# Attention with a routed FFN on eight cores: the last stage in other buffers, the projection weight fetched at step 908, positions in the statistics table, rotations in parts, a ring of four

## What was changed

The last stage of the routed block gets other places in `FA` and in the buffers of the base rows, so that the projection weight (`wo`) and the block of query block 0 (`ot[0]`) no longer lie over its data. The weight is fetched at step 908, when the second FFN product is done. The rows `zx` and most of `x1` are gathered earlier. The last stage has two halves with empty steps between them, 18 steps in all for 17. Positions come as a column of the statistics table in place of four gathers of their own. A rotation is cut into parts that are issued at the steps behind it, and the routed block's rotations have scratch of their own (`fr`). The ring `pt` has four buffers for six.

```diff
-RING = 6
+RING = 4
-FINAL_STEPS = 17
+FINAL_STEPS = 18
-NCONST = 11
+NCONST = 12
+    fr = sb("fr", [128, 2, 512], F32)
-    bt = sb("bt", [128, 512], F32)
-    bd = sb("bd", [128, 512], F32)
-    bx = sb("bx", [128, 512], F32)
+    bb = sb("bb", [128, 1536], F32)
+    bt, bd, bx = bb[:, 0:512], bb[:, 512:1024], bb[:, 1024:1536]
-    zx = [ff(28 + 4 * k, D) for k in range(4)]
-    zs = [ff(44 + 4 * k, D) for k in range(4)]
+    zx = [ff(20 + 4 * k, D) for k in range(4)]
+    zs = [bb[:, 0:1024], ff(59, D)]
-    wo = fb(0, NP * D).rearrange("p (c o) -> p c o", c=NP)
-    ot = [fb(16 + 8 * j, 7 * 512).rearrange("p (c t) -> p c t", c=7) for j in range(2)]
-    sgt = [ff(32 + 4 * j, D) for j in range(2)]
-    at = [ff(40 + 4 * j, D) for j in range(4)]
+    wo = fb(36, NP * D).rearrange("p (c o) -> p c o", c=NP)
+    ot = [fb(k, 7 * 512).rearrange("p (c t) -> p c t", c=7) for k in (52, 20)]
+    sgt = [ff(4 * j, D) for j in range(2)]
+    at = [ff(k, D) for k in (8, 12, 16, 28)]
...
         def rope(cos, sin, dst, rt=None, ru=None):
+            rest_all()
             b = turn()
...
             e.tensor_copy(r_q, b).then_inc(*t.up(sem["v_turn"]))
-            e.wait_ge(sem["v_turn"], t.k)
+            ropes[0] += 1
+            rt, ru = (dst, r_s) if rt is None else (rt, ru)
+            rest[0] = turned(t.k, cos, sin, dst, rt, ru)
+
+        def turned(copied, cos, sin, dst, rt, ru):
+            e.wait_ge(sem["v_turn"], copied)
             e.stream_shuffle(r_s.bitcast(I32), r_q.bitcast(I32), SHUF).then_inc(*c.up(sem["v_own"]))
-            rt, ru = (dst, r_s) if rt is None else (rt, ru)
             e.tensor_tensor(rt, r_q, cos, ALU.mult).then_inc(*c.up(sem["v_own"]))
-            own()
+            shuffled = c.last
+            yield
+            e.wait_ge(*shuffled)
             e.tensor_tensor(ru, r_s, sin, ALU.mult).then_inc(*c.up(sem["v_own"]))
-            own()
+            rotated = c.last
+            yield
+            e.wait_ge(*rotated)
             e.tensor_tensor(dst, rt, ru, ALU.add).then_inc(sem["v_rope"], 1)
...
             for n in range(GATHER_STEPS):
                 if n == POS_STEP:
-                    e.wait_ge(sem["dPO"], 16 * 4)
-                    e.tensor_copy(posf, posc).then_inc(sem["v_pos"], 1)
+                    e.wait_ge(sem["dST"], 16 * 4)
+                    e.tensor_copy(posf[:, 0:4], stc[:, :, 5]).then_inc(*c.up(sem["v_own"]))
+                    own()
+                    e.transpose(posr, posf).then_inc(sem["v_pos"], 1)
...
-                if fp:
-                    e.wait_ge(sem["a_fex"], 4 * (fp - 1) + 1 + j)
-                rope(fcos, fsin, (fq if j == 0 else fk)[fp % 2], ms[j][:, 0:512], ms[j][:, 512:1024])
+                rope(fcos, fsin, (fq if j == 0 else fk)[fp % 2], fr[:, 0, :], fr[:, 1, :])
...
             e.wait_ge(sem["v_turn"], t.k)
+            AT["w2"] = side.now
             for k in range(4):
                 e.tensor_scalar(x1[:, k, :], x1[:, k, :], stc[:, k, 0:1], None, ALU.mult).then_inc(*c.up(sem["v_own"]))
-            for _ in range(6):
+            for _ in range(2):
                 yield None
...
             for k in range(4):
                 e.wait_ge(sem["a_zt"], k + 1)
-                e.scalar_tensor_tensor(zs[k], zs[k], 1.0, x1[:, k, :], ALU.add, ALU.mult).then_inc(*c.up(sem["v_own"]))
-                own()
+                e.scalar_tensor_tensor(x1[:, k, :], zs[k % 2], 1.0, x1[:, k, :], ALU.add, ALU.mult).then_inc(*c.up(sem["v_own"]))
                 e.tensor_scalar(zt, zx[k], stc[:, k, 1:2], stc[:, k, 2:3], ALU.subtract, ALU.mult).then_inc(*c.up(sem["v_own"]))
...
                 e.tensor_tensor(zx[k], zx[k], zt, ALU.add).then_inc(sem["v_z"], 1)
                 if k < 3:
                     e.wait_ge(sem["v_z"], k + 1)
                 yield None
+                if k == 1:
+                    for _ in range(5):
+                        yield None
...
         for i in range(NS):
...
+            rest_part()
             side.step(i)
...
     def sync_prog(e):
...
+            if i == AT["w2"]:
+                e.wait_ge(sem["p_turn"], TURN[("w2", 3, 1, 3)])
+                e.wait_ge(sem["dPW"], 16)
+                e.dma_start(out=wo, in_=wo_b.rearrange("(c p) o -> p c o", p=128)).then_inc(sem["dWO"], 16)
...
-        e.wait_ge(sem["dZS"], 16 * 8)
         for k in range(4):
             e.wait_ge(sem[f"dO{k}"], 16 * (NU - NQB) // 4)
-        e.wait_ge(sem["dPW"], 16)
-        e.dma_start(out=wo, in_=wo_b.rearrange("(c p) o -> p c o", p=128)).then_inc(sem["dWO"], 16)
         for qb in range(2):
+            if qb:
+                e.wait_ge(sem["dZS"], 16 * 8)
             e.dma_start(out=ot[qb], in_=o_scr[0:7, :, qb * 512:(qb + 1) * 512].rearrange("c p t -> p c t")).then_inc(sem[f"dOT{qb}"], 16)
...
     def gpsimd_prog(e):
...
-        e.memset(posc[:, 3:4], 0).then_inc(*c.up(sem["g_own"]))
         own()
-        for k in range(4):
-            gather(posc[:, k:k + 1], pos_in, k, "dPO")
...
-        e.wait_ge(sem["p_turn"], TURN[("av", NP - 1, 1)])
+        gather(x1[:, 0, :], x_in, 0, "dXB")
+        e.wait_ge(sem["p_turn"], TURN[("av", NP - 2, 0)])
+        gather(x1[:, 1, :], x_in, 1, "dXB")
...
             for hb in range(2):
+                if g == 3 and hb == 0:
+                    e.wait_ge(sem["v_g"], 32)
+                    for k in (1, 2, 3):
+                        gather(zx[k], x_in, k, f"dZX{k}")
+                        e.wait_ge(sem["p_turn"], TURN[("w2", 3, 0, k)])
+                    gather(zx[0], x_in, 0, "dZX0")
...
-        for k in range(4):
-            gather(zx[k], x_in, k, f"dZX{k}")
```

More of the change, by code:

```diff
@@ L205 @@
 ROUND_STEPS = 6
-NCONST = 11
+NCONST = 12
 SEMS = (
     "a_bt a_c a_ex a_fex a_h a_ht a_own a_r a_r1 a_rm a_sin a_th a_zt dA0 dA1 dA2 dA3 dBS dBX "
-    "dC dL1 dL2 dM1 dMK dMT dO0 dO1 dO2 dO3 dOT0 dOT1 dPB dPC dPO dPS dPW dRB dRW dSG0 dSG1 dST dSTW dTB dUA "
[1 row of a table added]
     "dUB dUK0 dUK1 dW10 dW11 dW12 dW13 dW20 dW21 dWD dWO dWS0 dWS1 dX0 dX1 dX2 dX3 dX4 "
@@ L226, in build_program @@
     m_in = ein("m", [8 * S, S // 8])
-    pos_in = ein("pos", [S, 1], I32)
+    pos_in = ein("pos", [128, NT], I32)
     wdq_t = ein("wdq_t", [D, C]); wdkv_t = ein("wdkv_t", [D, C])
@@ L306, in build_program @@
     selh = sb("selh", [128, 32], I32)
-    posc = sb("posc", [128, 4], I32)
-    posf = sb("posf", [128, 4], F32)
+    posi = sb("posi", [128, NT], I32)
+    posf = sb("posf", [128, 32], F32)
+    posr = sb("posr", [128, 32], F32)
     stc = sb("stc", [128, 4, 8], F32)
@@ L820, in own @@
             e.wait_ge(*c.last)
+        rest = [None]
         def rope(cos, sin, dst, rt=None, ru=None):
+            rest_all()
             b = turn()
@@ L828, in rope, with rest_part, rest_all @@
             e.tensor_copy(r_q, b).then_inc(*t.up(sem["v_turn"]))
-            e.wait_ge(sem["v_turn"], t.k)
+            ropes[0] += 1
[3 more added lines that the diff above has]
+            e.wait_ge(sem["v_turn"], copied)
             e.stream_shuffle(r_s.bitcast(I32), r_q.bitcast(I32), SHUF).then_inc(*c.up(sem["v_own"]))
-            rt, ru = (dst, r_s) if rt is None else (rt, ru)
             e.tensor_tensor(rt, r_q, cos, ALU.mult).then_inc(*c.up(sem["v_own"]))
-            own()
+            shuffled = c.last
+            yield
+            e.wait_ge(*shuffled)
             e.tensor_tensor(ru, r_s, sin, ALU.mult).then_inc(*c.up(sem["v_own"]))
-            own()
+            rotated = c.last
+            yield
+            e.wait_ge(*rotated)
             e.tensor_tensor(dst, rt, ru, ALU.add).then_inc(sem["v_rope"], 1)
-            ropes[0] += 1
+        def rest_part():
+            if rest[0] is not None and next(rest[0], "end") == "end":
+                rest[0] = None
+        def rest_all():
+            while rest[0] is not None:
+                rest_part()
         def k_turn(p, tb):
@@ L1142, in sc @@
                 for h in range(2):
+                    if kc + h == 0:
+                        rest_all()
                     b = turn()
@@ L1147, in sc @@
                         e.wait_ge(sem["a_fex"], n - 1)
-                    if h == 0:
-                        e.wait_ge(sem["v_rope"], ropes[0])
                     e.scalar_tensor_tensor(ms[n % 2][:, h * 512:(h + 1) * 512], b, 0.125, mask[:, kc, :], ALU.mult, ALU.add).then_inc(*t.up(sem["v_turn"]))
@@ L1284, in ffn @@
                 e.wait_ge(sem["a_zt"], k + 1)
-                e.scalar_tensor_tensor(zs[k], zs[k], 1.0, x1[:, k, :], ALU.add, ALU.mult).then_inc(*c.up(sem["v_own"]))
+                e.scalar_tensor_tensor(x1[:, k, :], zs[k % 2], 1.0, x1[:, k, :], ALU.add, ALU.mult).then_inc(*c.up(sem["v_own"]))
+                e.tensor_scalar(zt, zx[k], stc[:, k, 1:2], stc[:, k, 2:3], ALU.subtract, ALU.mult).then_inc(*c.up(sem["v_own"]))
                 own()
-                e.tensor_scalar(zt, zx[k], stc[:, k, 1:2], stc[:, k, 2:3], ALU.subtract, ALU.mult).then_inc(*c.up(sem["v_own"]))
```

(45 more changed lines are left out.)

## The program it belongs to

```python
xn = layernorm(x)                                  # x: (4, 4096, 1024)
# attention, 16 heads of 64, low rank projections, output s
h = layernorm(xn) * ln_scale + ln_bias
c_q, c_kv = h @ w_down_q.T, h @ w_down_kv.T        # 512 wide
q, k = rope(heads(c_q @ w_up_q.T)), rope(heads(c_kv @ w_up_k.T))
v = heads(c_kv @ w_up_v.T)
s = merge(softmax(q @ k.T / 8) @ v) @ w_out.T + xn
# routed block on the 511 tokens of highest weight, output g
w = xn @ router_w + router_b
sel = tokens of the 511 largest w, sorted          # sel_mask: w > the 512th
x_sel, pos_sel, m_sel = xn[sel], pos[sel], mask[sel, sel]
x1 = x_sel + attention(rmsnorm(x_sel), pos_sel, m_sel) @ wo
x2 = x1 + gelu(rmsnorm(x1) @ w1) @ w2
f = scatter(x2 * w[sel] at sel) + xn * (1 - sel_mask)
out = x + s * silu(f)
```

## Where the time went without the edit

| | before |
|---|---|
| median of 3 runs | 1595.73 us (1590.65 to 1599.38) |
| profiled execution, its own time | 1602.86 us |
| its span, slowest core (3) | 1601.0 us |
| spans of the other cores | 1553.7 to 1588.2 us |
| TensorE busy | 1294.0 us, 81% |
| ScalarE busy | 1205.3 us, 75% |
| VectorE busy | 874.7 us, 55% |
| GpSimd busy | 159.8 us, 10% |
| chain that ended last | TensorE 52%, VectorE 21%, issue 10%, ScalarE 8%, DMA 5% |

### Profiler output for the unedited kernel

The page is one execution under the profiler, slowest core; times in us unless marked ns, Lnnn a source line. Parts: engine busy times, 40 slices in busy tenths (PEclk is TensorE's granted clock), DMA queues, the critical chain, the costliest instruction groups (busy, mean ns, idle before and its releaser), DMA issues.

```text
span 1601.0 us, 39710 instructions; the slowest of 8 cores (1553.7 to 1601.0 us)
## 1 busy us (share of the span) xinstructions
PE 1294.0 (81%) x14115; PEld 723.7 (45%) x14115; DVE 874.7 (55%) x1853; ACT 1205.3 (75%) x1316; POOL 159.8 (10%) x184
## 2 busy tenths in 40 slices
PE   0787787866575778899788888999999999974997
PEld 0444344533253534455445554465455445532553
DVE  2678478645633346666566356726645655362334
ACT  1677777856563777789778788899898889982982
POOL 2011000031223300000000200001001000021000
PEclk9999998987687878889999999999999999976999
DMA  9533611127475823223421653426254252016567
GB/s 202 157 103 105 99 27 35 47 27 122 115 154 109 175 50 48 47 37 51 78 60 45 117 90 51 73 59 90 57 95 58 45 90 25 5 57 204 177 199 249
DMA packets 145835, 145.35 MB, mean 91 GB/s; under 512 B 74731, under 2 KB 116715, under 8 KB 145232
## 3 DMA queue, kind: packets, MB, share of 16 engines
q0 software_dynamic: 78048, 51.02, 23.0%
q1 hardware_dynamic: 65536, 88.75, 18.6%
q10 hardware_dynamic: 2064, 3.05, 0.6%
HBM read 136.76 MB, written 46.79 MB: 115 GB/s over the span
## 4 chain that ended last, share of the span: by engine, by line
PE 52%; DVE 21%; issue 10%; ACT 8%; DMA 5%; another core or an unknown queue 2%; DVEq 1%; ACTq 1%; POOL 1%; SPq 0%; POOLq 0%
PE PS L790 14%; ACT pt L1554 6%; PE PA L805 6%; PE PB L805 5%; PE PG L698 4%; PE PG L484 3%; PE PG L448 3%; PE PG L427 3%; DVE r_q L828 3%; PE PG L683 3%; PE PG L592 2%; DVE r_s L830 2%; PE PS L744 2%; DVE r_s L834 2%
## 5 line engine op out<-in xcount | busy, mean ns | idle before, releaser
L1554 ACT ACTIVATE pt<-PS 128x1024 bf16<-128x1024 f32 x1024 | 1017.3, 1025 | 282.8 <-PE PS L790 183.6
L790 PE MATMUL PS<-qt,kt 64*128 64x512 bf16 x2048 | 423.1, 408 | 86.6 <-ACT pt L1554 74.3
L805 PEld LDWEIGHTS PA<-vt,pt 128*128 128x128 bf16 x4096 | 249.0, 101 | 238.3 <-issue 112.5
L805 PE MATMUL PA<-vt,pt 128*128 128x65 bf16 x4096 | 305.5, 198 | 31.5 <-DVE oq L881 31.4
L805 PE MATMUL PB<-vt,pt 128*128 128x65 bf16 x4096 | 303.2, 198 | 4.9 <-issue 4.4
L805 PEld LDWEIGHTS PB<-vt,pt 128*128 128x128 bf16 x4096 | 203.9, 100 | 6.0 <-issue 3.9
L790 PEld LDWEIGHTS PS<-qt,kt 64*128 64x128 bf16 x2048 | 102.7, 93 | 161.7 <-issue 110.7
L828 DVE CAST r_q<-PG 128x512 bf16<-128x512 f32 x112 | 77.1, 689 | 153.2 <-PE PG L427 71.3
L427 PE MATMUL PG<-ckv,wk 128*128 128x512 bf16 x256 | 81.8, 405 | 6.4 <-DVE FA L1150 3.6
L484 PE MATMUL PG<-FA 128*128 128x512 bf16 x224 | 68.3, 396 | 20.4 <-DMA FA<-o_scr 15.9
L448 PE MATMUL PG<-wv,ckv 128*128 128x128 bf16 x1024 | 83.1, 228 | 1.4 <-issue 1.4
(11 more groups left out here) (237 smaller groups left out, 1506.0 us busy)
## 6 DMA issues: line engine op xcount, KB each, us to landing
FA<-x SPq DMA_DIRECT2D x32, 512.0 KB, 3.8
bx<-x SPq DMA_DIRECT2D x32, 256.0 KB
sg_scr<-bt SPq DMA_DIRECT2D x32, 256.0 KB
a_scr<-bx SPq DMA_DIRECT2D x32, 256.0 KB
mt_scr<-FA SPq DMA_DIRECT2D x32, 256.0 KB
FA<-fw POOLq DMA_DIRECT2D x32, 256.0 KB, 4.7
FA<-fw POOLq DMA_DIRECT2D x8, 1024.0 KB, 9.4
FA<-sg_scr SPq DMA_DIRECT2D x16, 512.0 KB, 4.8
```

The lines of the kernel that those rows point to most:

```text
L790: m = e.matmul(sb_[:, h * 512:(h + 1) * 512], kt[64 * h:64 * h + 64, p % 2, kc * 128:(kc + 1) * 128], qt[64 * h:64 * h + 64, p % 2, qb * 5 ...
L805: m = e.matmul((PA, PB)[h][:, c * 128:c * 128 + 65], pt[:, i % RING, h * 512 + c * 128:h * 512 + (c + 1) * 128], vt[:, p % 2, kc, h * VW:h ...
L1554: e.activation(pt[:, i % RING, :], s_bank(i), AF.Exp, scale=0.125).then_inc(sem["a_ex"], 1)
```

## Expected

It took the last routed stage, then the projection weight's fetch, as the stretch where TensorE stands (8.72 and 15.95 us). 1595.7 - 17 (last stage) - 6 (rest) gave about 1573 us, between 1558 and 1589.

## On the chip

Faster: a run takes 4.2% less time than it did.

The changed kernel takes 1530.67 us (median of 4 runs, 1522.04 to 1544.97) against 1597.56 us: ratio 0.958, 95% interval 0.951 to 0.965, some 67 us less. I had predicted 1573 us with a range down to 1558. The average of the mean spans (the mean over the 8 cores) is 1568.3 us over 19 executions of the kernel before that were timed beside the experiments (1567.3 to 1568.9 in each of their three groups), and 1503.1 us over three of the changed kernel: 65 us less.

A forecast was written before the change was run, and what follows sets the result against it.

The forecast's parts named there:

- all else: Outside the last stage: rotation waits 5 us together, positions and earlier gathers 0 to 3 us, entered as 6 us.
- The rest is small: Everything outside the last stage: ring never bound, rotations keep their work, 5 us from waits, positions and gathers 0 to 3.
- 5 us together: Rotations: waits between their parts may be filled, and the routed block's no longer wait for ScalarE; an estimated 5 us gained.
- strongest way to the other side: 112 rotations end a step or two later; 0.3 us wait each costs 34 us, time 1613; chance of slower 0.05.
- The last stage, 16 to 19 us: Routed block's end: weight fetch needs neither last stage nor scatters, projection starts near 1448 not 1467.4, 16 to 19 us go.
- The path: Output projection starts some 3 us after the quotient; its third turn needs scattered rows, in place near 1459 as TensorE arrives.
- Two terms: Last stage on VectorE: work unchanged, rows gathered ahead, one wait per round gone; 3 us less, ending near 1444.
- Positions and earlier gathers, 0 to 3 us: Positions and the gathers moved earlier: a gain of 0 to 3 us.
- The ring of four costs nothing: Ring of buffers: it never bound, since an exponential needs only value products TensorE issued ahead of its scores.

## Review

### Why the prediction missed: a VectorE busy 55% of the time held TensorE in one place after another

The prediction was 1573 us, 17 from the last stage and 6 from all else; measured were 1530.7, 67 us less than before.

**The main cause.** The cut of the rotations into parts is worth the most. With it undone the kernel took 1561 and 1565 us in two trials, a ratio to the kernel before of 0.986 and 0.984 where the whole change has 0.958, and the mean span over the cores grew by 38 and 37 us (averages over the executions). Put alone into the kernel before, it took 29 us off the time and 36 off the mean span. A rotation is a copy out of PSUM and four operations in a dependent chain (two wait for the copy, the third for the first, the last for the third), 2.6 to 3.4 us in one block of VectorE's fixed order, while a step lasts about 1.1. Whatever VectorE does next for TensorE stands behind this block: the score operation or copy that frees one of the two PSUM banks, and the quotient that frees the accumulators. With the operations issued at the steps behind, the same work, with the same durations, lets those through. In one stretch of twelve steps the score operation began 1.50 us behind the copy and not 2.55, and TensorE waited 0.66 us for it and not 1.50. Over the whole program TensorE stood 118.7 us for VectorE before the change and 78.2 us after it (means over the cores). In the routed attention (steps 256 to 448) these waits fell from 31.8 to 15.6 us, and with the rotations alone put back in one piece they were 30.3. A rotation in one piece, but a step later, saved 8 of the 31 us that the parts save over steps 256 to 448 and 512 to 908, and 14 of the 37 to 38 us of mean span: it lets the quotient pass, but the next score operation still waits behind four operations.

**The step that failed: "The rest is small", with rotations, their waits and the routed block's scratch at "5 us together".** I counted VectorE's work, which did not change, and took as gain only the waits of the operations for each other and the routed block's wait for ScalarE. I did not ask who waits behind the block. The cut alone is worth 36 to 38 us of mean span; the scratch is worth at most 5 us in its stretch and nothing in the time. The page of before had a sign: three lines of the rotation stand among the largest of the chain that ended last (L828, its copy, and L830 and L834), 7% of the span together, on an engine that was idle 45% of the time. The first line is of the kernel before, the second of the changed one, where only the copy (L832) is left among them:

```profile
PE PS L790 14%; ACT pt L1554 6%; PE PA L805 6%; PE PB L805 5%; PE PG L698 4%; PE PG L484 3%; PE PG L448 3%; PE PG L427 3%; DVE r_q L828 3%; PE PG L683 3%; PE PG L592 2%; DVE r_s L830 2%; PE PS L744 2%; DVE r_s L834 2%
PE PS L791 14%; ACT pt L1589 6%; PE PA L806 6%; PE PB L806 5%; PE PG L699 4%; PE PG L684 3%; PE PG L485 3%; PE PG L449 3%; PE PG L428 3%; DVE r_q L832 2%; PE PS L745 2%; PE PG L593 2%; DMA FA<-rw 1%; DMA FA<-a_scr 1%
```

The sign is in the lines and not in the total: VectorE's share of the chain went only from 21% to 19%. The prediction's strongest way to the other side, that each rotation ends a step or two later and TensorE waits for it, did not show: on every core TensorE waited once for the end of a rotation, 3.2 us, and the kernel before has the same wait.

**The last stage, 16 to 19 us: near.** With it put back alone the mean span grew by 15.6 us on average (17.1 us behind step 908 in the profiled execution), and TensorE stood 9.3 and 17.3 us, where the kernel before had 8.7 and 16.0. Between the two kernels as they are, the steps from 908 to the end gained 13.8 us. The path was as described: the output projection began at 1390.2 us, 5 us after the last stage's end on VectorE, where with the old stage put back it began 21 us after it (1406.9); the first scattered rows that it reads back landed at 1401.2, and its third turn waited 0.8 us. Two terms were off: the stage became 2 us shorter on VectorE and not 3 (34.6 us for 36.4), and ScalarE now waits inside it for VectorE (1.6 and 3.6 us ahead of its third and fourth tanh; TensorE's next scores wait 2.4 and 4.8 us for it), so that steps 908 to 928 take 30.9 us and not 25.5. Steps 931 to 960, which held the stand for the fetch, take 40.5 us and not 60.8.

**Positions and earlier gathers, 0 to 3 us: too small.** Steps 128 to 192 lost 10.7 us. Writing the positions in 4-byte pieces again brought 7.0 of them back in the trace, but the time of that kernel (1525.6 us) was not longer and its average mean span only 2 us longer, so I claim it for the stretch alone. Over steps 120 to 160, which gained 10.3 us, it brought back 3.2; whether the four gathers of positions are the rest was not tested. The Trainium skill ("DMA: Bandwidth & Descriptors", Specifications) gives 512 B as the least transfer for line rate, with read-modify-write below it. The trace agrees that such writes are slow (8 to 66 GB/s beside 65 to 230), and it shows the large gathers beside them held as well; whether read-modify-write is why, no run here shows. The changed write, in rows of 128 bytes, is under that size too. The earlier gather of x1 is worth 5 us: before, on core 4, VectorE stood for it at the first turn of the routed output projection, as the list of waits from 868 to 882 us says,

```profile
DVE FA L1196 <- DMA FA<-x,selc: 5.7, 1, 5.7
```

and every kernel with the early gather took 71.3 to 72.2 us for steps 448 to 512, the two without it 76.8 and 76.7. It had no run of its own.

**The ring of four costs nothing: right, as far as steps 512 to 908 show it.** The kernel before with only the rotations cut kept its ring of six, and these steps took 457.2 us there and 457.1 with the ring of four.

Added up in average mean spans: 36 to 38 for the rotations, 16 for the last stage, 2 for the write of the positions, and 5 for the gather of x1 (from its stretch), 59 to 61 of the 65 measured. The 4 to 6 us that are left are open; the gathers of the positions, which had no run of their own, may have a share.

### What to carry to other kernels

On an engine that serves another through a few buffers, look at how long the longest block of dependent operations is against the other's step, not at its busy share: issue first the operation that frees a buffer, and spread the dependent rest over the steps behind it. Moving the block as a whole was not enough here: it gave 14 us of mean span and the cut 37. When a load waits for a stage only because it lies over that stage's data, another place for it can be worth the whole load, here 16 us; and a step counter that all variants share (the start of the n-th exponential) shows in one table where each variant's microseconds lie.

### What the runs showed of the hardware

- A write of 512 positions to DRAM in 4-byte pieces held up the gathers beside it. On core 3 of the kernel before, the DMA engines moved 0 to 41 GB/s for some 20 us, and the gathers' packets of 4096 bytes took 1.1 to 5.4 us on average between 352 and 372 us (means of stretches of 4 us), one of them 15.7. In the changed kernel they took 0.2 to 0.3 us there, and in the changed kernel with the 4-byte write alone put back 0.9 to 1.9 us between 352 and 364 us.
- ScalarE stood twice there, 10.1 and 9.2 us between 346 and 367 us, for something that no instruction of the core released. The first stand began at 346.3 us, before the burst of 4-byte packets at 350, and the changed kernel has one of 10 to 14 us on cores 4 to 7 at step 120 or 121, so the write is not their only cause; what is stays open.
- The Trainium skill ("DVE: scalar operands, raw-bit mode, write accounting and state across instructions", Flops that outlive an instruction) calls VectorE's queue one in-order queue. The timelines agree: the copy of a transposed block, whose products TensorE had finished by 781.7 us, began only behind the rotation ahead of it, 3.35 us after that rotation's copy, with one piece (780.94 to 784.29), and 1.76 us after it with parts (755.00 to 756.76).
- Two profiled executions of the same order of instructions had mean spans of 1548.5 and 1534.6 us, yet agreed within 1 us over steps 256 to 448 and 512 to 908, and the averages over five and three executions were 1541.0 and 1540.3. In the first, cores 2 and 3 had a granted clock of 0.87 over their first 190 us (0.98 to 0.99 in the other), and they reached step 0 some 11 us later than the six others.
